# Moving one depthwise tap to TensorE and reordering a software-pipelined scan

## The chip, the cores and the metric

One core of one Trainium2 chip. The metric is device time in microseconds (us) of one execution. An engine executes its own queue strictly in the order written; engines meet only at semaphores. TensorE is PE, VectorE DVE, ScalarE ACT, GpSimd POOL, and SyncE (SP) issues most DMAs.

## The reference, cut to what matters

Input x is (16, 128, 56, 56). Layer 0 is a block with window attention, layer 1 a 3x3 convolution followed by a state-space scan. The parts that the change touches:

```python
# layer 0: depthwise 5x5 on the values, added to the attention output
lepe = _dwconv(v_img, lepe_w, lepe_b).transpose(0, 2, 3, 1)
o = (o + lepe) @ wo_w + wo_b
...
# layer 1: each token run of 8 steps x 16 channels goes through _mamba
xc = silu(causal_conv4(xi)); z = other half of in_proj
dt = softplus(xc-projection); Bm, Cm = other projections of xc
dA = exp(dt * A);  dBx = dt * Bm * xc
h = dA * h + dBx;  y = sum_state(h * Cm)      # scan over 8 steps
out = ((y + D * xc) * silu(z)) @ out_proj
```

A last stage applies group norm, silu and the residual.

## The kernel before, in words

Three programs run one after the other: `layer0`, `sequences`, `normalise`. Each engine's queue is written out by hand.

**layer0** runs 16 images. Per image, the attention loop runs over 25 pairs of windows (p = 0 to 24). For a pair, PE computes scores (L796), DVE takes row maxima (L525), ACT exponentiates (L395), DVE and ACT share the normalisation (L536, L405), PE transposes (L809, L821), ACT evacuates (L414, L422), PE attends (L833). The 5x5 depthwise convolution (25 taps, "lepe") is cut: `PTAP` taps, the last ones, are diagonal matmuls on PE that accumulate in the same PSUM group as the attention output (`convolve`, L851); `VTAP = 25 - PTAP` taps are DVE instructions over one third of an image each (L554), so DVE has 3 x VTAP of them; `PACE` spreads those that remain after the 25 early ones, one or two to a pair. Four pairs form a group; when a group is done DVE adds it to `oacc` (`merge`, L573). `convolve(p)` gives tap i to the step of the group for which `(i + 1) * 4 // (PTAP + 1)` is that step.

**sequences** runs 100 chunks (NCH). A chunk has 32 units k, one per inner channel group. For a unit, PE repeats two rows into PSUM: `repeat_u(k)` into one of three `b_ub` banks and `repeat_dt(k)` into one of two `b_db` banks (both L1609). ACT makes the decay (`decay`, L1357, or L1352 for the four units in `AHEAD`), DVE multiplies by B (`states_in`, L1501) and scans (`recur`, L1516), POOL multiplies a pair of states by C (`products`, L1217) and PE adds eight matmuls for four units into `b_acc` (`add`, L1645). DVE's body is: for each k, `states_in(k + 1)`, `recur(k)`; after k = 8 `gate` of the last chunk (L1492), after k = 10 `front` (L1484), the end of the softplus that makes dt of the next chunk.

The next chunk's inputs are made inside this one. On PE the body goes through steps s = 0 to 31; step s begins with `repeat_u(s + 2)`, which may start when scan s - 1 is done. Then come, at steps set by `if s == ...` and by the table `DECAYS_AT`: `conv_odd` (two fp32 matmul groups, 512 and 384 wide, `b_db` <- `b_wtap`), two `gates` (`b_wze`), `repeat_dt` of units 7 to 20, `add`, two `steps` (`b_misc` <- `b_wdt`, L1597), `skip`, `project`, `project_bc`, `turn`, `conv_even`. ACT's queue at the start of a chunk is: `convolved`, `gates`, a table load, `decay` 7, `stepped` 0 (L1312, reads what `steps` 0 wrote), `decay` 8, `stepped` 1, `decay` 9, two of three softplus parts, `decay` 10, the third, and on. `repeat_dt(k)` waits for `decay(k - 2)`, since the bank is the same. `kept` copies B and C of the next chunk.

The unrolled bodies repeat with a loop jump after each third chunk. `ub` unit numbers below that belong to a chunk count from 0 at its start.

Of the kernel before, what the change touches and what calls it, by code (L numbers as in the profile page):

```python
# [51 lines left out]
def layer0(nc, d, x3_dram, ys_dram):  # L52

    ctx = ExitStack()
    with ctx:
        def sb(name, shape, dt=FP32):
            return ctx.enter_context(nc.sbuf_tensor(name, shape, dt))
# [10 lines left out]

        PTAP = 4
        VTAP = LEPE_TAPS - PTAP
        CUTS = (0, 19, 38, H)
        THIRDS = len(CUTS) - 1
# [48 lines left out]
        wc1 = sb("wc1", [C, 1])  # L123
        wtap = sb("wtap", [C, PTAP, C])

# [818 lines left out]
def sequences(nc, d, ys_dram, xr_dram):  # L944

    ctx = ExitStack()
    with ctx:
# [8 lines left out]
        def sem(name):  # L956
# [10 lines left out]
        QUADS = UNITS // Q  # L967
        DEEP, PDEEP, PARS = 8, 8, 3
        LEAD = 7
        DECAYS_AT = {4: (7, 8), 5: (9,), 6: (10,), 8: (11,), 9: (12,), 10: (13, 14), 11: (15, 16), 12: (17, 18),  # L970
                     13: (19, 20)}


# [106 lines left out]
        def before_end(n, left):  # L1080

            return not isinstance(n, int) or n + left < NCH
# [169 lines left out]
        def _(act):  # L1252
# [75 lines left out]
            def kept(n, par, x):  # L1328

                act.wait_ge(s_bp, ONE + 2 * n + x + 1)  # L1330
                if not early(n, 3):
                    act.wait_ge((s_bk, s_pm)[x], ONE + (PLAIN, PAIRS)[x] * n - 2 * (PLAIN, PAIRS)[x])
                    if x == 0:
                        act.wait_ge(s_sb, ONE + len(AHEAD) * n - 2 * len(AHEAD))
                nc.scalar.activation((bn, cn)[x][:, par, :], misc[:, :], ACT.Copy).then_inc(s_bn, 1)
# [11 lines left out]
            def decay(n, k):  # L1347
                act.wait_ge(s_dr, unit(n, k))
                if k in AHEAD:
                    if not is_first(n):  # L1350
                        act.wait_ge(s_sc, unit(n - 1, k))
                    nc.scalar.activation(own(k), db[k % 2][:, :], ACT.Copy).then_inc(s_a, 1)  # L1352
                    return
                if not (is_first(n) and k < DEEP):
                    act.wait_ge(s_sc, unit(n, k - DEEP))
                q, e = channel(k)
                nc.scalar.activation(later(dA[:, k % DEEP, :]), later(db[k % 2][:, :]), ACT.Exp,  # L1357
                                     scale=negA[:, 8 * q + e:8 * q + e + 1]).then_inc(s_a, 1)
# [37 lines left out]
            def body(n, par):  # L1396
                first, more = is_first(n), before_end(n, 1)
                nxt = (par + 1) % 3
                if more:
                    convolved(n + 1, nxt)  # L1400
                    gates(n + 1, nxt)
                    exp_set()
                decay(n, 7)
                if more:
                    stepped(n + 1, 0)
                decay(n, 8)
                if more:
                    stepped(n + 1, 1)
                decay(n, 9)
                if more:  # L1410
                    softplus(n + 1, 0)
                    softplus(n + 1, 1)
                decay(n, 10)
                if more:
                    softplus(n + 1, 2)
                for k in range(11, 17):
                    decay(n, k)
                if more:
                    high(0, n + 1)
                for k in range(17, 20):  # L1420
                    decay(n, k)
                if more:
                    high(1, n + 1)
                decay(n, 20)
                if not first:
                    evac(n - 1)
                decay(n, 21)
                if more:
                    middle(0, n + 1)
                decay(n, 22)  # L1430
                decay(n, 23)
                decay(n, 24)
                if more:
                    kept(n + 1, nxt, 0)
                decay(n, 25)
                decay(n, 26)
                if more:
                    middle(1, n + 1)
                decay(n, 27)
                if before_end(n, 2):  # L1440
                    reorder(n + 2)
                for k in range(28, 32):
                    decay(n, k)
                    if k == 28 and more:
                        kept(n + 1, nxt, 1)
                    if k == 29:
                        decay_in_place(n, par, 24)
                    if k == 31:
                        decay_in_place(n, par, 26)
                if before_end(n, 2):  # L1450
                    turned(n + 2)
                if more:
                    decay(n, UNITS)
                    decay(n, UNITS + 1)
                decay_in_place(n, par, 28)
                if more:
                    for k in range(UNITS + 2, UNITS + 4):
                        decay(n, k)
                decay_in_place(n, par, 30)
                if more:  # L1460
                    for k in range(UNITS + 4, UNITS + LEAD):
                        decay(n, k)
# [5 lines left out]
        def _(dve):  # L1468
# [53 lines left out]
            def body(n, par):  # L1522
                more = before_end(n, 1)
                for k in range(UNITS):
                    if k + 1 not in AHEAD and (k + 1 < UNITS or more):
                        states_in(n, par, k + 1)
                    recur(n, par, k)
                    if k == 8 and not is_first(n):
                        gate(n - 1, (par - 1) % 3)
                    if k == 10 and more:  # L1530
                        front(n + 1)

            chunks(dve, body)
# [3 lines left out]
        def _(pe):  # L1537
# [36 lines left out]
            def conv_odd(n, k):  # L1574
                if k == 0 and not is_first(n):
                    pe.wait_ge(s_a, unit(n - 1, 6))
                m = pairs(db[0], wtap[:, 1 - k], k, k == 0, k == 1)
                if k == 1:
                    m.then_inc(s_x, 1)

            def gates(n, h):
                if h == 1:
                    pe.wait_ge(s_xe, ONE + 2 * n + 1)
                elif not is_first(n):
                    pe.wait_ge(s_a, unit(n - 1, 5))
                pairs((db[1], misc)[h], wze[:, h], 0, True, True).then_inc(s_z, 1)
# [96 lines left out]
            def body(n, par):  # L1683
                first, more = is_first(n), before_end(n, 1)
                nxt = (par + 1) % 3
                for s in range(UNITS):
                    if s + 2 < UNITS or more:
                        repeat_u(n, par, s + 2)

                    if s == 0 and more:  # L1690
                        conv_odd(n + 1, 0)
                    if s == 1 and more:
                        conv_odd(n + 1, 1)
                    if s == 2 and more:
                        gates(n + 1, 0)
                    if s == 3 and more:
                        gates(n + 1, 1)
                    for k in DECAYS_AT.get(s, ()):
                        repeat_dt(n, par, k)
                    if s >= 14 and (s + 7 < UNITS or more):  # L1700
                        repeat_dt(n, par, s + 7)

                    if s in (4, 7) and not first:
                        add(n - 1, 5 + s // 3)
                    if s >= 11 and s % 4 == 3:
                        add(n, s // 4 - 2)
                    if s == 5 and more:
                        steps(n + 1, nxt, 0)
                    if s == 6 and more:
                        steps(n + 1, nxt, 1)  # L1710
                    if s in (9, 10):
                        skip(n, par, s - 9)
                    if s in (12, 13) and not first:
                        if more:
                            project(n - 1, s - 12, s_pre, ONE + 2 * n + 4)
                        else:
                            project(n - 1, s - 12, s_bn, ONE + 2 * n + 2)
                    if s == 17 and more:
                        if first:
                            project_bc(n + 1, nxt, 0, s_pre, ONE + 2 * n + 4)  # L1720
                        else:
                            project_bc(n + 1, nxt, 0, s_oe, ONE + n)
                    if s == 21 and more:
                        project_bc(n + 1, nxt, 1, s_bn, ONE + 2 * n + 3)
                    if s == 24 and before_end(n, 2):
                        turn(n + 2)
                    if s in (25, 28, 30) and before_end(n, 2):
                        conv_even(n + 2, (25, 28, 30).index(s))

            chunks(pe, body)  # L1730
            add(NCH - 1, 6)
# [259 lines left out]
```

## Time and profile before

| what | value |
|---|---|
| median of 3 runs | 10379.68 us (10379.57 to 10392.65) |
| profiled execution | 10379.57 us, span 10377.5 us |
| DVE busy | 8804.0 us (85% of the span) |
| PE busy | 8302.5 us (80%), granted clock 0.925 of full speed on average |
| ACT, POOL busy | 6518.4 us (63%), 6399.7 us (62%) |

A timeline row gives start, duration, engine, line, operation, out<-in, how many instructions were merged, and in brackets the idle time of the engine before it with the work that ended it. Idle time in brackets is the thing to look for: it names who was late. The granted clock (PEclk) of a stretch says what share of full speed TensorE had.

### The profile page before, as it was taken

The numbers are of one execution on the slowest core, as the hardware profiler recorded it, in microseconds if no ns is written. First come the engines' busy times: TensorE is split into PE (matmuls) and PEld (weight loads), VectorE is DVE, ScalarE is ACT, GpSimd is POOL, SyncE is SP. The second block draws the span as 40 slices with busy tenths as digits, with TensorE's granted clock in tenths as the row PEclk, the third lists the DMA queues.
The fourth block names the chain that finished last, engine by engine and source line by source line (L and its number), as shares of the span: only waits on it lengthen the run. The fifth ranks groups of instructions, "written<-read, shape, count | busy, mean of one in ns | idle before, by whom it ended". The sixth has DMA issues, their size and how long they took to land. (4 is left out here: it accounts for less than half of the span.)

```text
span 10377.5 us, 200007 instructions
## 1 busy us (share of the span) xinstructions
PE 8302.5 (80%) x61242; PEld 3543.2 (34%) x61242; DVE 8804.0 (85%) x10615; ACT 6518.4 (63%) x12597; POOL 6399.7 (62%) x4046
## 2 busy tenths in 40 slices
PE   6999999999889998777777777777777777777760
PEld 3555555555555554222222222222222222222210
DVE  7777777777777775999999999999999999999984
ACT  5666666666666665666666666666666666666643
POOL 3222222222323321889888888898988989888870
PEclk9999999999999998899999999999999999999975
DMA  2222332222333332111111111111111111111129
GB/s 69 70 70 70 77 74 70 70 70 70 77 78 76 76 75 54 35 37 39 34 41 35 35 40 34 38 38 34 42 34 37 39 34 41 35 36 40 34 56 267
DMA packets 855791, 590.87 MB, mean 57 GB/s; under 512 B 621424, under 2 KB 725872, under 8 KB 848464
## 3 DMA queue, kind: packets, MB, share of 16 engines
q1 hardware_dynamic: 751440, 423.61, 17.7%
q0 software_dynamic: 49152, 100.76, 2.7%
q10 hardware_dynamic: 54016, 51.91, 1.6%
q8 instruction: 599, 9.81, 0.4%
q14 instruction: 584, 4.78, 0.2%
HBM read 109.27 MB, written 103.81 MB: 21 GB/s over the span
## 5 line engine op out<-in xcount | busy, mean ns | idle before, releaser
L1217 POOL TENSOR_TENSOR b_hh<-b_hh,b_cn 128x1024 f32<-128x1024 f32 x1600 | 3742.3, 2362 | 365.0 <-DVE b_hh L1516 364.1
L1516 DVE TENSOR_TENSOR_SCAN b_hh<-b_dA,b_ub 128x512 f32<-128x512 f32 x2800 | 3360.9, 1203 | 0.0
L278 POOL DMA_DIRECT2D kvsel<-kv x1536 | 1104.9, 722 | 2814.8 <-issue 2413.4
L1357 ACT ACTIVATE b_dA<-b_db,b_negA 128x448 f32<-128x448 f32 x2800 | 1731.0, 633 | 847.5 <-PE b_db L1609 815.7
L1501 DVE TENSOR_TENSOR b_ub<-b_ub,b_bn 128x512 f32<-128x512 f32 x2800 | 1891.5, 676 | 276.0 <-PE b_ub L1609 258.5
L1609 PE MATMUL b_ub<-b_rows,b_pick 96*64 96x512 bf16 x6400 | 1367.5, 424 | 927.4 <-DVE b_hh L1516 843.3
L1609 PEld LDWEIGHTS b_ub<-b_rows,b_pick 96*64 96x64 bf16 x6400 | 359.5, 108 | 3145.8 <-DVE b_hh L1516 2407.2
L1609 PE MATMUL b_db<-b_rows,b_pick 96*64 96x512 bf16 x6400 | 1198.5, 395 | 257.1 <-ACT b_dA L1357 256.7
L554 DVE SCALAR_TENSOR_TENSOR oacc<-vpad,vec,oacc 128x1064 f32<-128x1064 f32 (+1 forms) x982 | 1257.5, 1301 | 11.5
L1645 PE MATMUL b_acc<-b_hh,b_gather 64*32 64x512 f32 x12800 | 952.6, 654 | 36.0 <-POOL b_hh L1217 34.5
L769 PE MATMUL upper<-x3pad,wconv 128*128 128x448 f32 x2016 | 821.8, 549 | 0.0
L395 ACT ACTIVATE prob<-score,nmax 128x256 f32<-128x256 f32 (+1 forms) x1600 | 738.4, 483 | 130.2 <-issue 86.4
L525 DVE TENSOR_REDUCE nmax<-score 128x2 f32<-128x512 f32 (+1 forms) x800 | 513.1, 682 | 112.7 <-PE score L796 112.5
L809 PE MATMUL turn<-ident,prob 128*128 128x128 f32 (+1 forms) x3200 | 433.9, 280 | 160.7 <-ACT prob L405 154.7
L1516 DVE TENSOR_TENSOR_SCAN b_hh<-b_ub,b_su 128x512 f32<-128x512 f32 x400 | 485.7, 1214 | 67.9 <-POOL b_su L1224 52.2
L769 PEld LDWEIGHTS upper<-x3pad,wconv 128*128 128x128 f32 x2016 | 388.0, 194 | 380.5 <-issue 379.6
L1609 PEld LDWEIGHTS b_db<-b_rows,b_pick 96*64 96x64 bf16 x6400 | 368.7, 110 | 434.2 <-ACT b_dA L1357 377.2
L1224 POOL TENSOR_TENSOR b_su<-b_su,b_bn 128x512 f32<-128x512 f32 x400 | 511.0, 1278 | 1.1 <-ACT b_su L1352 1.0
L588 DVE SCALAR_TENSOR_TENSOR x<-xpad,vec,x 128x3136 f32<-128x3136 f32 x136 | 472.9, 3477 | 0.9
L602 DVE TENSOR_TENSOR xn<-score,rstd 128x448 f32<-128x448 f32 x119 | 74.0, 622 | 467.7 <-ACT rstd L381 466.5
L809 PEld LDWEIGHTS turn<-ident,prob 128*128 128x128 f32 (+1 forms) x3200 | 363.2, 145 | 280.2 <-issue 268.2
L851 PE MATMUL upper<-vpad,wtap 128*128 128x384 f32 (+6 forms) x1536 | 449.6, 415 | 0.0
(190 smaller groups left out, 13505.3 us busy)
## 6 DMA issues: line engine op xcount, KB each, us to landing
b_rows<-b_term SPq DMA_DIRECT2D x2400, 64.0 KB, 2.0
kvsel<-kv SPq DMA_DIRECT2D x1600, 64.0 KB, 2.2
kvsel<-kv POOLq DMA_DIRECT2D x1536, 64.0 KB
xpad<-in_x SPq DMA_DIRECT2D x18, 1568.0 KB, 10.7
ys<-ysb ACTq DMA_DIRECT2D x16, 1600.0 KB, 9.4
b_yc<-ys SPq DMA_DIRECT2D x100, 256.0 KB, 2.7
xr<-b_xo SPq DMA_DIRECT2D x100, 256.0 KB, 2.7
x<-x3pad SPq DMA_DIRECT2D x16, 1568.0 KB, 18.2
```

The costliest lines, as they stand in the source:

```text
L278: eng.dma_start(kvsel[:, slot, j, :, WPIX * t:WPIX * (t + 1)].unsqueeze(1), kv[:, bass.ds(at[t], 1), :, :]).then_inc((s_kv, s_kg)[j][slot] ...
L395: nc.scalar.activation(prob[rows(p), u, h], score[rows(p), h, 0:TOPK * WPIX], ACT.Exp, bias=nmax[rows(p), u, h:h + 1], accum_out=psums[row ...
L525: nc.vector.tensor_reduce(out=nmax[rows(p), u, h:h + 2], in_=score[rows(p), h:h + 2, 0:TOPK * WPIX], axis=AXX, op=ALU.max, negate=True).th ...
L554: nc.vector.scalar_tensor_tensor(out=oacc[:, lo:up, :], in0=src, scalar=v("lepe_w", k), in1=oacc[:, lo:up, :], op0=ALU.mult, op1=ALU.add). ...
L769: m = nc.tensor.matmul(bank[6 + (s + 1) % 2][:, 0:STRIP], wconv[:, k], x3pad[:, 1 + WS * s + dy:1 + WS * (s + 1) + dy, 1 + dx:1 + dx + W], ...
L809: m = nc.tensor.transpose(turn[:, 2 * h + c, rows(p)], prob[rows(p), u, h, C * c:C * (c + 1)], ident[rows(p), rows(p)])
L1217: nc.gpsimd.tensor_tensor(out=now, in0=now, in1=cn[:, par, :].unsqueeze(1).broadcast_to([C, 2, HT]), op=ALU.mult).then_inc(s_pm, 1)
L1357: nc.scalar.activation(later(dA[:, k % DEEP, :]), later(db[k % 2][:, :]), ACT.Exp, scale=negA[:, 8 * q + e:8 * q + e + 1]).then_inc(s_a, 1)
L1501: nc.vector.tensor_tensor(out=here[:, :], in0=here[:, :], in1=bn[:, (par + k // UNITS) % 3, :], op=ALU.mult).then_inc(s_bk, 1)
L1516: nc.vector.tensor_tensor_scan(hh[:, k // 2 % PDEEP, HT * (k % 2):HT * (k % 2 + 1)], rate, new, 0.0, ALU.mult, ALU.add).then_inc(s_sc, 1)
L1609: m = nc.tensor.matmul(out[MH * h:MH * (h + 1), :], pick[:, e], rows[:, x, (par + k // UNITS) % 3, q, HT * h:HT * (h + 1)], start=True, st ...
L1645: m = nc.tensor.matmul(acc[32 * q:32 * q + 32, HT * h:HT * (h + 1)], gather[MH * h:MH * (h + 1), e], hh[MH * h:MH * (h + 1), k // 2 % PDEE ...
```

## The change

`PTAP` goes from 4 to 5, so PE makes one tap more and DVE three instructions fewer per image. In `sequences`, items of the PE queue change their steps: both `conv_odd` stand at s = 0, the gates at 1 and 2, units 7 to 10 of `repeat_dt` one step earlier, unit 11 at 7, the first `add` of the last chunk at 3, `steps` at 4 and 5, `project_bc` at 16 and 17, `conv_even` at 25, 26 and 28. DVE's `front` follows unit 9 in place of unit 10. ACT's two `kept` move ahead of decays 24 and 25.

```diff
-        PTAP = 4
+        PTAP = 5
-        DECAYS_AT = {4: (7, 8), 5: (9,), 6: (10,), 8: (11,), 9: (12,), ...
+        DECAYS_AT = {3: (7, 8), 4: (9,), 5: (10,), 7: (11,), 9: (12,), ...
                 decay(n, 23)
+                if more:
+                    kept(n + 1, nxt, 0)
                 decay(n, 24)
                 if more:
-                    kept(n + 1, nxt, 0)
+                    kept(n + 1, nxt, 1)
...
-                    if k == 28 and more:
-                        kept(n + 1, nxt, 1)
...
-                    if k == 10 and more:
+                    if k == 9 and more:
                         front(n + 1)
...
                     if s == 0 and more:
                         conv_odd(n + 1, 0)
+                        conv_odd(n + 1, 1)
                     if s == 1 and more:
-                        conv_odd(n + 1, 1)
+                        gates(n + 1, 0)
                     if s == 2 and more:
-                        gates(n + 1, 0)
-                    if s == 3 and more:
                         gates(n + 1, 1)
...
-                    if s in (4, 7) and not first:
-                        add(n - 1, 5 + s // 3)
+                    if s in (3, 7) and not first:
+                        add(n - 1, 6 + s // 4)
+                    if s == 4 and more:
+                        steps(n + 1, nxt, 0)
                     if s == 5 and more:
-                        steps(n + 1, nxt, 0)
-                    if s == 6 and more:
                         steps(n + 1, nxt, 1)
...
-                    if s == 17 and more:
+                    if s == 16 and more:            # project_bc(.., 0, ..)
-                    if s == 21 and more:
+                    if s == 17 and more:            # project_bc(.., 1, ..)
-                    if s in (25, 28, 30) and before_end(n, 2):
-                        conv_even(n + 2, (25, 28, 30).index(s))
+                    if s in (25, 26, 28) and before_end(n, 2):
+                        conv_even(n + 2, (25, 26, 28).index(s))
```

On PE, steps 5 to 7 of a chunk of `sequences` before. `b_ub<-b_rows` is `repeat_u`, `b_db<-b_rows` is `repeat_dt`, `b_wdt` is `steps`, `b_gather` is `add`:

```order
L1609 MATMUL b_ub<-b_rows,b_pick 64x512 x2
L1624 REGISTER_ALU
L1609 MATMUL b_db<-b_rows,b_pick 64x512 x2
L1593 REGISTER_ALU
L1597 MATMUL b_misc<-b_xc,b_wdt 128x512
L1609 MATMUL b_ub<-b_rows,b_pick 64x512 x2
L1624 REGISTER_ALU
L1609 MATMUL b_db<-b_rows,b_pick 64x512 x2
L1597 MATMUL b_misc<-b_xc,b_wdt 128x512
L1609 MATMUL b_ub<-b_rows,b_pick 64x512 x2
L1640 REGISTER_ALU
L1645 MATMUL b_acc<-b_hh,b_gather 32x512 x8
```

The same place now, steps 4 to 7:

```order
L1609 MATMUL b_ub<-b_rows,b_pick 64x512 x2
L1624 REGISTER_ALU
L1609 MATMUL b_db<-b_rows,b_pick 64x512 x2
L1593 REGISTER_ALU
L1597 MATMUL b_misc<-b_xc,b_wdt 128x512
L1617 REGISTER_ALU
L1609 MATMUL b_ub<-b_rows,b_pick 64x512 x2
L1624 REGISTER_ALU
L1609 MATMUL b_db<-b_rows,b_pick 64x512 x2
L1597 MATMUL b_misc<-b_xc,b_wdt 128x512
L1609 MATMUL b_ub<-b_rows,b_pick 64x512 x4
L1624 REGISTER_ALU
```

The rows look alike, but the `repeat_u` rows are those of units 7, 8, 9 before and 6, 7, and 8 with 9 now: each `repeat_u` stands one `steps` later than it did.

At a chunk's start PE had (b_wtap into b_db is `conv_odd`, b_wze `gates`) and has now:

```order
 L1576 REGISTER_ALU
 L1564 MATMUL b_db<-b_yT,b_wtap 128x512
-L1617 REGISTER_ALU
-L1609 MATMUL b_ub<-b_rows,b_pick 64x512 x2
 L1564 MATMUL b_db<-b_yT,b_wtap 128x384
 L1617 REGISTER_ALU
```

`repeat_u` of unit 3 left its place between the two convolution matmuls and stands behind both.

## Rows read from the trace of the kernel before

**Rows 1.** Page, groups: busy us, mean ns | idle before.
```profile
PE 8302.5 (80%) x61242; PEld 3543.2 (34%) x61242; DVE 8804.0 (85%) x10615; ACT 6518.4 (63%) x12597; POOL 6399.7 (62%) x4046
...
L554 DVE SCALAR_TENSOR_TENSOR oacc<-vpad,vec,oacc 128x1064 f32<-128x1064 f32 (+1 forms) x982 | 1257.5, 1301 | 11.5
...
L851 PE MATMUL upper<-vpad,wtap 128*128 128x384 f32 (+6 forms) x1536 | 449.6, 415 | 0.0
```

**Rows 2.** Busy time by stretch: one image, six chunks, a chunk's start.
```profile
core 0: us, PE busy (x) PEld busy (x) DVE busy (x) ACT busy (x) POOL busy (x), PEclk, DMA share, GB/s
1846.40:2095.50 249.10, 226.61 (x1907) 130.30 (x1908) 187.14 (x257) 164.15 (x403) 69.03 (x96) 0.96 0.30 73
7015.00:7369.60 354.60, 279.19 (x1836) 87.24 (x1836) 335.38 (x374) 225.91 (x362) 316.94 (x151) 0.92 0.15 37
7112.00:7124.00 12.00, 10.29 (x46) 2.87 (x46) 11.19 (x13) 5.78 (x9) 12.00 (x7) 0.86 0.00 1
```

**Rows 3.** Waits, 4800 to 9800 us: total us, times, longest.
```profile
DVE b_ub L1501 <- PE b_ub L1609: 200.5, 281, 2.3
...
DVE b_hh L1516 <- POOL b_su L1224: 44.7, 85, 0.5
```

**Rows 4.** Instructions of L1492 (all) and conv_odd (4800 to 9800): ns min/median/max.
```profile
L1492 DVE TENSOR_TENSOR b_ym<-b_acc,b_zs x100: 1197/1199/1224, 4232.6 to 10070.2; 128x1024 f32<-128x1024 f32 x100
...
L1564 PE MATMUL b_db<-b_yT,b_wtap x340: 486/847/1223, 4811.7 to 9782.9; 128*128 128x512 f32 x85, 128*128 128x384 f32 x85
```

**Rows 5.** DVE timeline: multiplies of unit 9, then units 7, 8, 9.
```profile
7074.55 0.70 DVE L1501 TENSOR_TENSOR b_ub<-b_ub,b_bn 128x512 f32<-128x512 f32 x1 [1.02 <-PE b_ub L1609]
...
7127.71 0.67 DVE L1501 TENSOR_TENSOR b_ub<-b_ub,b_bn 128x512 f32<-128x512 f32 x1
...
7129.42 0.67 DVE L1501 TENSOR_TENSOR b_ub<-b_ub,b_bn 128x512 f32<-128x512 f32 x1
...
7131.43 0.70 DVE L1501 TENSOR_TENSOR b_ub<-b_ub,b_bn 128x512 f32<-128x512 f32 x1 [0.22 <-PE b_ub L1609]
```

**Rows 6.** PE timeline of that chunk's start.
```profile
7116.58 1.96 PE L1645 MATMUL b_acc<-b_hh,b_gather 64*32 64x512 f32 x16
7118.47 0.64 PE L1609 MATMUL b_ub<-b_rows,b_pick 96*64 96x512 bf16 x2
7119.04 1.13 PE L1564 MATMUL b_db<-b_yT,b_wtap 128*128 128x512 f32 x2
...
7120.43 0.91 PE L1564 MATMUL b_db<-b_yT,b_wtap 128*128 128x384 f32 x2
...
7123.06 1.12 PE L1564 MATMUL b_misc<-b_yT,b_wze 128*128 128x512 f32 x2
...
7125.20 1.09 PE L1645 MATMUL b_acc<-b_hh,b_gather 64*32 64x512 f32 x16
...
7126.82 0.41 PE L1609 MATMUL b_db<-b_rows,b_pick 96*64 96x512 bf16 x2 [0.19 <-ACT b_dA L1357]
7127.16 1.12 PE L1597 MATMUL b_misc<-b_xc,b_wdt 128*128 128x512 f32 x2
...
7129.59 0.41 PE L1609 MATMUL b_db<-b_rows,b_pick 96*64 96x512 bf16 x2 [0.97 <-ACT b_dA L1357]
7129.93 1.13 PE L1597 MATMUL b_misc<-b_xc,b_wdt 128*128 128x512 f32 x2
7130.98 0.41 PE L1609 MATMUL b_ub<-b_rows,b_pick 96*64 96x512 bf16 x2
```

**Rows 7.** ACT timeline of the same stretch.
```profile
7124.84 1.28 ACT L1306 ACT_TABLE_LOAD   x1
7126.14 0.63 ACT L1357 ACTIVATE b_dA<-b_db,b_negA 128x448 f32<-128x448 f32 x1
7128.32 0.69 ACT L1312 ACTIVATE b_pre<-b_misc,b_vp 128x512 f32<-128x512 f32 x1 [1.55 <-PE b_misc L1597]
7128.91 0.63 ACT L1357 ACTIVATE b_dA<-b_db,b_negA 128x448 f32<-128x448 f32 x1
```

**Rows 8.** DVE timeline in the attention loop: three merges of a group.
```profile
1889.95 0.75 DVE L573 TENSOR_TENSOR oacc<-upper,oacc 128x448 f32<-128x448 f32 x2
...
1906.42 0.76 DVE L573 TENSOR_TENSOR oacc<-upper,oacc 128x384 f32<-128x384 f32 x2
...
1924.07 0.75 DVE L573 TENSOR_TENSOR oacc<-upper,oacc 128x320 f32<-128x320 f32 x2
```

More of the change, by code:

```diff
@@ L969, in sequences @@
         LEAD = 7
-        DECAYS_AT = {4: (7, 8), 5: (9,), 6: (10,), 8: (11,), 9: (12,), 10: (13, 14), 11: (15, 16), 12: (17, 18),
+        DECAYS_AT = {3: (7, 8), 4: (9,), 5: (10,), 7: (11,), 9: (12,), 10: (13, 14), 11: (15, 16), 12: (17, 18),
                      13: (19, 20)}
```

## Prediction

> **What bounds the kernel now.** I read the page first: DVE is the busiest engine, PE next [rows 1], but an average over two unlike layers says little, so I split the span. One image of layer 0 takes 249.1 us and there PE is the fuller engine, 226.6 us against 187.1 [rows 2]. Six chunks of `sequences` take 354.6 us, DVE busy 335.4 of them, with POOL at 316.9 [rows 2]. The reader should see there that DVE bounds the chunks: it idles 19.2 us in six, 3.2 us a chunk. The 100 gates run from 4232.6 to 10070.2 us, so a chunk takes 5837.6 / 99 = 59.0 us and a microsecond in each is worth 99 us [rows 4].
>
> Next I read the waits. Over 4800 to 9800 us (5000 / 59.0 = 84.7 chunks) DVE waits 200.5 us for PE's `repeat_u`, 2.4 us a chunk, and 44.7 us for POOL's own-state product, 0.53 us a chunk [rows 3]. Then I asked where in a chunk the first of these lies. It recurs at the multiply of unit 9: 1.02 us in one chunk, 0.22 in the next [rows 5]. The PE and ACT timelines show why, and this chain is the heart of the matter:
>
> - PE ends the second `gates` matmul, ACT evacuates it and loads a table (from 7124.84), then runs decay 7 (7126.14) [rows 7].
> - PE's `repeat_dt(9)` waits for decay 7 (7126.82), then `steps` 0 (7127.16) [rows 6].
> - ACT waits 1.55 us for it, copies (7128.32), runs decay 8 (7128.91) [rows 7].
> - PE's `repeat_dt(10)` waits 0.97 us for decay 8 (7129.59), then `steps` 1 (7129.93), and only then `repeat_u(9)` at 7130.98 [rows 6]. DVE's multiply of unit 9 follows at 7131.43, 0.22 us late [rows 5].
>
> PE executes in order, so a `repeat_u` behind a waiting `repeat_dt` is late for DVE although nothing that it needs is missing.
>
> **The change part by part.**
>
> *The start of the chunk on PE.* The chain ahead of `steps` 1 keeps all of its members. What leaves it is one `repeat_u`, that of unit 5, which now stands behind the second `gates`; a repeat's place is worth 0.34 us (7129.59 to 7129.93) [rows 6]. So the chain ends 0.34 us earlier, and `repeat_u` behind `steps` 1 would start at 7130.98 - 0.34 = 7130.64. The `add` that moves from step 4 to 3 takes 1.09 us [rows 6] beside the ACT part of the chain (evacuation, table load 1.28 us, decay 7) [rows 7]: it is hidden there now as before.
>
> But the `repeat_u` behind it is now that of unit 8. DVE took unit 8 at 7129.42, without waiting, and takes a unit each 1.71 us (7127.71 to 7129.42) [rows 5]. From PE's start to DVE's start there are 7131.43 - 7130.98 = 0.45 us [rows 5, 6]. So:
>
> - new multiply of unit 8, with all times counted in this chunk: 7130.64 + 0.45 = 7131.09, where it was 7129.42 (+1.67).
> - new multiply of unit 9: 7131.09 + 1.71 = 7132.80, where it was 7131.43: **+1.37 us**.
>
> The new wait replaces the old one, so the net does not depend on how long the old one was, as long as there was one: in chunks with 1.02 us it is the same 1.71 - 0.34. A smaller wait arises ahead of it: `repeat_u(3)` stands behind the 384-wide convolution (0.91 us, its place some 0.84) and comes about half a microsecond too late for DVE. It is inside the 1.37, since it only takes from the wait at unit 8.
>
> *What is given back.* `front` after unit 9: its input, the third softplus part, was done before unit 10 and moves 0.34 us earlier still, so DVE doesn't wait, and the work of DVE is the same. POOL gets dt earlier relative to the scans, but its later work waits for ACT copies that stand behind decays 16 and 21, and these are tied to the scans by `repeat_u`. POOL's wait of 0.53 us a chunk [rows 3] could vanish: the relief is between 0 and 0.53. I take 0.2, nearer to nothing, since ACT's part moves with the scans. The two `kept` and `project_bc` run at steps in which PE and ACT idle for DVE; POOL and DVE need B and C only in the next chunk. They cost nothing there. If their cover were gone, a `project_bc` of some 1.03 us of PE would delay one `repeat_u`. `conv_even` at 26 and 28 delays `repeat_u` of unit 29 by some 0.4 us, hidden behind POOL's waits at units 28 and 30.
>
> Net per chunk 1.37 - 0.2 = 1.17; times 99 = **+116 us**, with ends at 1.37 - 0.53 = 0.84 (+83) and 1.37 (+136).
>
> *PTAP.* DVE loses 3 of its 63 tap instructions per image, at most 1.30 us each by mean [rows 1]: 3 x 1.3 x 16 = 62 us at most. PE gains a tap: the four taps took 449.6 us in all [rows 1], so one takes 112 us, 7.0 us an image, without the last small group. Between merges there are 16.47 us where the pace gives DVE 6 taps and 17.65 where it gives 7 [rows 8]; the new pace gives 5 or 6. That speaks for 1.2 us less in about half the groups, 3 us an image. But the fifth tap makes one step in each group hold two taps, about 1.1 us between the scores and the transposes, and PE is the fuller engine of an image [rows 2]; where DVE has one tap instruction it is then waiting for the scores. I count 6 times 1.1 us added, some 3 us of it hidden. Together about 0.6 us longer an image: **+10 us**. Ends: -62 (all of DVE's part shows, none of PE's) and +60 (half of PE's 112 shows).
>
> Sum: 10379.6 of the profiled execution (its span 10377.5 and 2.1 around it; the median of the runs is 10379.7, the same) + 116 + 10 = 10505.
>
> **The rivals.**
>
> *Slower clock.* At the chunk's end PE waits for DVE again and again; `conv_even` moves away from step 30, and so takes away what PE had to do there. In the stretch around a chunk's start the granted clock is 0.86 [rows 2], a mix of the two levels of 1.2 and 2.4 GHz, and the `add` at 7116.58 takes 1.96 us where the one at 7125.20 takes 1.09 [rows 6]. `conv_odd` has a median of 847 ns between 486 and 1223 [rows 4], so about half of the chunks start slow. If all did, four matmuls lose some 0.25 us each over the mean and the chain about 0.85 us: 99 x 0.85 = 84 more, 10590.
> The Trainium skill ("TensorE: Matmul & The Clock Gate", part 1, the HAM clock gate) says that the throttled clock is the default and activity releases it. By that rule less work ahead of the start is bad; the trace agrees so far that the slow `add` follows PE's waits for DVE.
>
> *Faster clock, on the other side.* If instead the moved work lets PE reach the chunk's start at full speed, the `add` costs 0.87 less (1.96 - 1.09) and `conv_odd` is always fast, 0.85 less: 1.72 against 1.37. From 1.37 us on, this decides for faster. The chunk gains 0.35 + 0.2, 55 us, and the lighter DVE in layer 0 perhaps 30: 10295. For it: chunks differ already. Against it: the change adds nothing to PE in steps 29 to 31.
>
> *Given back in full.* The `add` alone gets fast (0.87) and POOL's wait goes (0.53): 1.37 - 1.40 is nothing, and the result is within 0.2%, 10380. This needs POOL to gain on the scans, and I found ACT and PE tied to them.
>
> **How the numbers follow.** Forecast 0.68; slower clock 0.12; full return 0.09; faster clock 0.11. About 0.2% (21 us) is what a measurement of this kernel can tell from no change. Slower: 0.68 + 0.12, the forecast's own ends being 10400 (+83 - 62) and 10576, and little of it within 0.2%: 0.80. Same 0.09, faster 0.11. The range leaves out the two low rivals, and holds most of the slow clock: 10395 to 10610.
>
> **What would show it.** Right: in the new trace the multiply of unit 8 waits for PE's `repeat_u` by 1 us or more and that of unit 9 not at all; PE's order there is `repeat_dt(10)` waiting for ACT, `steps`, `repeat_u`; the gates stand 60.2 us apart on average; DVE's waits for `repeat_u` rise from 2.4 to about 3.6 us a chunk. An image stays near 249 us with DVE less busy by 3.7 and PE more by 7. Wrong: chunks of 59 us or less; `repeat_u` of unit 8 on time because the chain began more than a microsecond earlier (look at the duration of the `add` ahead of the chunk's start); or an image that differs by more than 4 us.

## The result: 1.8% slower, and the profile after

The changed kernel takes 10568.08 us (median of four runs, 10556.45 to 10581.08) against 10379.62 us (10378.56 to 10392.65): 1.0179 times, with a 95% interval of 1.0162 to 1.0197, or +188 us. The forecast was +125 us, 10505. Its sign and most of its size came out; the profile says that a good part of the reasons did not.

The profiled execution took 10566.67 us. Its page, to be read beside [rows 1]:

```profile
span 10564.6 us, 200712 instructions
PE 8593.4 (81%) x61658; PEld 3655.3 (35%) x61658; DVE 8682.6 (82%) x10568; ACT 6501.9 (62%) x12597; POOL 6485.6 (61%) x4046
PEclk9999999999999998888888898988888889888885
...
L525 DVE TENSOR_REDUCE nmax<-score 128x2 f32<-128x512 f32 (+1 forms) x800 | 513.9, 684 | 211.3 <-PE score L796 210.8
L851 PE MATMUL upper<-vpad,wtap 128*128 128x384 f32 (+5 forms) x1920 | 551.6, 419 | 0.0
```

DVE works 121.4 us less than in [rows 1] and still ends later, so it idles more. PE is busier by 290.9 us, of which the fifth tap is only 551.6 - 449.6 = 102.0: much of the rest is the same matmuls at a lower clock (the slices of `PEclk` read 8 through most of the chunks, and the mean granted clock of the execution is 0.899, where it was 0.925).

Where the 187.1 us between the two profiled spans lie follows from two instructions that recur, the gate of a chunk and an instruction that occurs once an image:

```profile
L1492 DVE TENSOR_TENSOR b_ym<-b_acc,b_zs x100: 1197/1198/1225, 4302.1 to 10271.5; 128x1024 f32<-128x1024 f32 x100
L639 DVE MATCH_VALUE_LOAD ix<-mx,lg x17: 83/83/83, 122.3 to 4144.2; 49x8 f32 x17
```

- Chunks: (10271.5 - 4302.1) / 99 = 60.30 us, where [rows 4] give 58.97. That is +131.8 us in all.
- Ahead of the first gate: 4302.1 - 4232.6 = +69.5 us. Nearly all of it is layer 0, whose image takes (4144.2 - 122.3) / 16 = 251.4 us; the kernel before has 247.2 by the same count.
- Behind the last gate: 293.1 instead of 307.3 us, -14.2.

The waits between 4900 and 9900 us show what the chunks lose. Columns are as in [rows 3]:

```profile
DVE b_ub L1501 <- PE b_ub L1609: 435.3, 393, 2.6
```

The groups of the same stretch (columns of [rows 1]):

```profile
L1217 POOL TENSOR_TENSOR b_hh<-b_hh,b_cn 128x1024 f32<-128x1024 f32 x1316 | 3154.6, 2415 | 407.9 <-DVE b_hh L1516 407.5
L1484 DVE SCALAR_TENSOR_TENSOR b_pre<-b_pre,b_sp 128x1024 f32<-128x1024 f32 x83 | 99.5, 1198 | 0.0
```

And `conv_odd` there (columns of [rows 4]):

```profile
L1564 PE MATMUL b_db<-b_yT,b_wtap x328: 486/592/1223, 4943.1 to 9859.5; 128*128 128x512 f32 x82, 128*128 128x384 f32 x82
```

DVE's waits for `repeat_u` went from 200.5 [rows 3] to 435.3 us, 5.2 a chunk where I had forecast 3.6. `front` (L1484) takes 1198 ns; more on it below. And `conv_odd` at the start of the chunk has a median of 592 ns where [rows 4] have 847: the chunk's start has become faster in most chunks, not slower.

The DVE timeline of one chunk, its last units and the first units of the next, shows where the waits are:

```profile
7050.22 0.70 DVE L1501 TENSOR_TENSOR b_ub<-b_ub,b_bn 128x512 f32<-128x512 f32 x1 [1.65 <-PE b_ub L1609]
7053.48 0.70 DVE L1501 TENSOR_TENSOR b_ub<-b_ub,b_bn 128x512 f32<-128x512 f32 x1 [0.33 <-PE b_ub L1609]
...
7072.02 0.70 DVE L1501 TENSOR_TENSOR b_ub<-b_ub,b_bn 128x512 f32<-128x512 f32 x1 [0.23 <-PE b_ub L1609]
...
7078.31 1.20 DVE L1484 SCALAR_TENSOR_TENSOR b_pre<-b_pre,b_sp 128x1024 f32<-128x1024 f32 x1
```

The third line is the multiply of unit 8, where I had forecast a wait of a microsecond or more: it waits 0.23 us. The large new wait is at unit 27, followed by one at unit 29. Ahead of them PE did this:

```profile
7038.41 1.09 PE L1645 MATMUL b_acc<-b_hh,b_gather 64*32 64x512 f32 x16
...
7041.27 0.41 PE L1609 MATMUL b_ub<-b_rows,b_pick 96*64 96x512 bf16 x2 [1.08 <-DVE b_hh L1516]
...
7044.69 0.64 PE L1609 MATMUL b_ub<-b_rows,b_pick 96*64 96x512 bf16 x2 [0.76 <-DVE b_hh L1516]
...
7045.68 1.96 PE L1645 MATMUL b_acc<-b_hh,b_gather 64*32 64x512 f32 x16
...
7048.57 1.12 PE L1556 MATMUL b_misc<-b_ident,b_yr 128*128 128x128 f32 x4
```

Between 7036 and 7045 us PE has, apart from one `add`, step after step two small repeats and then about a microsecond of waiting for DVE's scan. Then the repeats go from 0.41 to 0.64 us and the `add` from 1.09 to 1.96: the engine has fallen from 2.4 to 1.2 GHz. `add` and `turn` at that clock make the next `repeat_u` 1.65 us late. The second half of `project_bc` used to stand in step 21, in the middle of this stretch; both halves now stand ahead of it, in steps 16 and 17. The granted clock of that stretch, and of the start behind it, in the kernel after:

```profile
7040.00:7058.00 18.00, 13.91 (x84) 3.81 (x82) 16.02 (x18) 10.81 (x22) 18.00 (x11) 0.81 0.26 64
7058.00:7070.00 12.00, 10.53 (x64) 3.10 (x64) 12.00 (x15) 7.58 (x10) 12.00 (x6) 1.00 0.00 0
```

The 18 us ahead of the chunk's start in the kernel before:

```profile
7093.00:7111.00 18.00, 13.44 (x110) 4.08 (x110) 17.81 (x21) 11.88 (x22) 18.00 (x11) 1.00 0.39 99
```

The clock is the third number from the end of a row. Before, it is 1.00 ahead of the start and 0.86 at the start [rows 2]; after, 0.81 ahead of it and 1.00 at it. The half-speed stretch has moved from the chunk's start to its steps 23 to 25. It is so in most chunks: of 93 in either trace, the `add` at the start takes more than 1.2 us in 73 before and in none after, and between 4900 and 9900 us unit 27 waits 1.5 us or more in 73 chunks of 82.

### The profile page after: what moved, and what is told of

It reads as the page before. It is cut to its first block and busy times, and to the rows that moved or that the text cites. A ratio compares the mean times of both kernels' runs of the same rounds, so it can differ in the third digit from the quotient of the medians.

```text
span 10564.6 us, 200712 instructions
## 1 busy us (share of the span) xinstructions
PE 8593.4 (81%) x61658; PEld 3655.3 (35%) x61658; DVE 8682.6 (82%) x10568; ACT 6501.9 (62%) x12597; POOL 6485.6 (61%) x4046
## 5 line engine op out<-in xcount | busy, mean ns | idle before, releaser
L1217 POOL TENSOR_TENSOR b_hh<-b_hh,b_cn 128x1024 f32<-128x1024 f32 x1600 | 3833.7, 2414 | 496.0 <-DVE b_hh L1516 495.6
L1609 PE MATMUL b_ub<-b_rows,b_pick 96*64 96x512 bf16 x6400 | 1407.6, 441 | 946.3 <-DVE b_hh L1516 901.3
L1609 PE MATMUL b_db<-b_rows,b_pick 96*64 96x512 bf16 x6400 | 1283.8, 424 | 203.5 <-ACT b_dA L1357 199.8
L554 DVE SCALAR_TENSOR_TENSOR oacc<-vpad,vec,oacc 128x1064 f32<-128x1064 f32 (+1 forms) x934 | 1199.7, 1302 | 11.4
L1645 PE MATMUL b_acc<-b_hh,b_gather 64*32 64x512 f32 x12800 | 1008.5, 692 | 3.0 <-POOL b_hh L1217 3.0
L525 DVE TENSOR_REDUCE nmax<-score 128x2 f32<-128x512 f32 (+1 forms) x800 | 513.9, 684 | 211.3 <-PE score L796 210.8
L851 PE MATMUL upper<-vpad,wtap 128*128 128x384 f32 (+5 forms) x1920 | 551.6, 419 | 0.0
```

The source lines that it names most:

```text
L554: nc.vector.scalar_tensor_tensor(out=oacc[:, lo:up, :], in0=src, scalar=v("lepe_w", k), in1=oacc[:, lo:up, :], op0=ALU.mult, op1=ALU.add). ...
L851: nc.tensor.matmul(gathering(k)[:, WPIX * at:WPIX * (at + c1 - c0)], wtap[:, i], vpad[:, WS * r + dy:WS * (r + 1) + dy, WS * c0 + dx:WS * ...
L1217: nc.gpsimd.tensor_tensor(out=now, in0=now, in1=cn[:, par, :].unsqueeze(1).broadcast_to([C, 2, HT]), op=ALU.mult).then_inc(s_pm, 1)
L1609: m = nc.tensor.matmul(out[MH * h:MH * (h + 1), :], pick[:, e], rows[:, x, (par + k // UNITS) % 3, q, HT * h:HT * (h + 1)], start=True, st ...
L1645: m = nc.tensor.matmul(acc[32 * q:32 * q + 32, HT * h:HT * (h + 1)], gather[MH * h:MH * (h + 1), e], hh[MH * h:MH * (h + 1), k // 2 % PDEE ...
```

## The experiments

The gates (L1492) of every run give its chunk, counted as in [rows 4]. "Before" ran again beside each group of runs, at 10385 to 10395 us, and each ratio is against that.

**The two layers apart.** The kernel before with the fifth tap alone, and with all edits of `sequences` and four taps.

```
-        PTAP = 4
+        PTAP = 5
```

> The kernel before with PTAP = 5 alone. Prices-from-the-profile theory (A): an image in the new kernel takes 251.4 us against 247.2, so 4.1 x 16 = +66 us (ratio 1.0064) come from here. Prediction's theory (B): +10 us (1.001), and the 66 us between the images of the two profiles would be something else.

> The kernel before with all edits of sequences and PTAP = 4. Theory A: the chunk goes from 58.97 to 60.30 us as in the new kernel, +132 us less what is gained behind the last chunk, so +120 to +132 (1.012). Theory B: +178 (1.017), the whole loss less 10.

```profile
L1492 DVE TENSOR_TENSOR b_ym<-b_acc,b_zs x100: 1197/1198/1225, 4274.6 to 10137.5; 128x1024 f32<-128x1024 f32 x100
```

```profile
L1492 DVE TENSOR_TENSOR b_ym<-b_acc,b_zs x100: 1197/1198/1225, 4245.3 to 10133.8; 128x1024 f32<-128x1024 f32 x100
```

Those are the gates of the first kernel and of the second. The tap alone: 10438.77 us, 1.0042 (1.0026 to 1.0059), +44; an image 249.5 us, a chunk 59.22. `sequences` alone: 10434.18 us, 1.0040 (1.0026 to 1.0054), +40; an image 248.1 us, a chunk 59.48. Each is slower, and their sum, 84 us, is less than half of the 188. The whole once more:

> The changed kernel itself once more, beside the others on one chip, since its two halves alone cost 44 and 40 us and the whole 188. Sum theory: the halves add and the first chip was unlike, about +85 us (1.008). Interaction theory: the whole is worse than its halves on any chip, +170 to +200 (1.018).

10553.91 us, 1.0163 (1.0134 to 1.0192), a chunk 60.33: the size is real. Its image takes 250.0 us, where the first profile of the same kernel gave 251.4. What is left over is taken up below.

**The head and the tail of the chunk.** The head: `DECAYS_AT`, `conv_odd`, `gates`, `add` and `steps` as changed. The tail: `project_bc` in steps 16 and 17, `kept`, and `conv_even` in 25, 26 and 28.

> The kernel before with only the start of the chunk rearranged on PE (conv_odd, gates, repeat_dt 7 to 11, add, steps one step earlier); front stays behind unit 10, the end of the chunk is as before. Chain theory (the prediction's): the repeat_u behind steps 1 is that of unit 8, +1.2 to +1.4 us a chunk, +120 to +136 us (1.012 to 1.013). Clock theory: the head costs little by itself, since in the new kernel unit 8 waits only 0.2 us in two of three chunks, and the loss lies at units 27 and 29 behind half-speed matmuls: within 30 us of before.

> The kernel before with only the end of the chunk rearranged (project_bc at 16 and 17 with the two kept, conv_even at 25, 26, 28). Clock theory: PE has nothing but repeats and one add in steps 18 to 23, runs at half speed at steps 23 to 25 and makes units 27 and 29 wait 1.7 and 0.9 us: +100 us or more (1.010), with a faster chunk start. Chain theory: nothing here, within 20 us of before.

The head alone: 10433.73 us, 1.0038 (1.0024 to 1.0052), a chunk 59.38, +0.41. Here the multiply of unit 8 does wait, 0.6 to 1.0 us in most chunks, and that of unit 3 up to 2.0. The tail alone: 10453.66 us, 1.0058 (1.0041 to 1.0074), a chunk 59.55, +0.58. Its new waits are at units 27 and 29 (1.6 and 0.9 us on average). I had costed the tail at nothing, and it is the dearer half.

**Which edit of the tail.** The changed kernel with `project_bc` back in steps 17 and 21 and `kept` back too.

```
-                    if s == 16 and more:
+                    if s == 17 and more:
...
-                    if s == 17 and more:
+                    if s == 21 and more:
                         project_bc(n + 1, nxt, 1, s_bn, ONE + 2 * n + 3)
```

> The changed kernel with project_bc back at steps 17 and 21 and the two kept back behind decays 24 and 28 (PTAP 5, head, front, conv_even as changed). Clock theory: PE has project_bc at step 21 again, stays at full speed through steps 23 to 25, the waits of units 27 and 29 go, and the chunk returns to 59.3 or less: 80 us or more below the changed kernel. Chain theory: project_bc stands where PE idles, so no difference from the changed kernel (within 20 us).

Its gates, and `conv_odd` between 4900 and 9900 us:

```profile
L1492 DVE TENSOR_TENSOR b_ym<-b_acc,b_zs x100: 1198/1199/1225, 4292.6 to 10162.8; 128x1024 f32<-128x1024 f32 x100
```

```profile
L1564 PE MATMUL b_db<-b_yT,b_wtap x336: 486/847/1223, 4932.8 to 9875.9; 128*128 128x512 f32 x84, 128*128 128x384 f32 x84
```

10473.83 us, 80 less than the changed kernel on the same chip (10553.91); a chunk 59.29. The wait at unit 27 is gone, and unit 8 now waits 0.95 to 1.03 us in most chunks, about what I had forecast for it. `conv_odd` is back at its median of 847 ns: the start is slow again. So the moved `project_bc`, together with the two `kept`, made the wait at unit 27, and it is also what freed the chunk's start. No run moves the two `kept` alone; they are ACT's, and the next run removes the wait with them still moved.

**Is it the clock?** If so, PE work that computes nothing new should help. In steps 18, 20, 21 and 22 of the kernel with the changed tail, the two matmuls of `repeat_dt` are issued four times over; they write the same values to the same place.

```
-            def repeat(out, x, par, k, done):
+            def repeat(out, x, par, k, done, again=0):
...
-                for h in range(2):
+                for h in (0, 1) * (again + 1):
...
-                        repeat_dt(n, par, s + 7)
+                        repeat_dt(n, par, s + 7, 3 if s in (18, 20, 21, 22) else 0)
```

> The kernel of e4_tail (project_bc, kept and conv_even moved, +59 us) in which repeat_dt of steps 18, 20, 21 and 22 makes its two matmuls four times instead of once; the same values are written, PE only works more where it idled for DVE. Clock theory: the clock stays full to step 25, the waits of units 27 and 29 vanish and the time falls to that of the kernel before or below it (0.995 to 1.001), although PE does 24 matmuls more a chunk. Chain theory or any theory of work moved onto a busy PE: the same as e4_tail or slower (1.006 or more).

PE of the kernel with the changed tail, then of the filled one, at the same place of a chunk:

```profile
7074.94 0.64 PE L1609 MATMUL b_ub<-b_rows,b_pick 96*64 96x512 bf16 x2 [1.09 <-DVE b_hh L1516]
7075.94 1.96 PE L1645 MATMUL b_acc<-b_hh,b_gather 64*32 64x512 f32 x16
7078.83 1.12 PE L1556 MATMUL b_misc<-b_ident,b_yr 128*128 128x128 f32 x4
```

```profile
7056.57 0.41 PE L1609 MATMUL b_ub<-b_rows,b_pick 96*64 96x512 bf16 x2 [0.44 <-DVE b_hh L1516]
7057.12 1.09 PE L1645 MATMUL b_acc<-b_hh,b_gather 64*32 64x512 f32 x16
7058.69 0.66 PE L1556 MATMUL b_misc<-b_ident,b_yr 128*128 128x128 f32 x4
```

10387.57 us, 0.9999 (0.9989 to 1.0009): the tail's whole loss of 0.58% is gone, with the order of the work left as the change has it. `add` and `turn` are at full speed, and unit 27 waits no more. The start of the chunk has gone back to what it was in the kernel before (`conv_odd` between 4900 and 9900 us):

```profile
L1564 PE MATMUL b_db<-b_yT,b_wtap x336: 486/847/1222, 4944.3 to 9855.3; 128*128 128x512 f32 x84, 128*128 128x384 f32 x84
```

The `add` at the start is slow in 73 of 93 chunks, as in the kernel before. So this kernel has the slow stretch of the kernel before, its mean granted clock (0.925) and its time, though its tail has the changed order. This is the run that settles the tail: its cost is the clock.

The same on the kernel before, whose slow stretch is the chunk's start (`repeat_dt` three times over in steps 28, 29 and 30):

> The kernel before in which repeat_dt of steps 28, 29 and 30 makes its two matmuls three times instead of once. Clock theory: PE reaches the chunk's start at full speed, add takes 1.09 instead of 1.96 us, the waits at units 2 and 3 vanish and that at unit 9 shrinks: 30 to 80 us faster (0.992 to 0.997). Chain theory: nothing gained, since DVE is served in time there, or slower by the work added.

Its gates:

```profile
L1492 DVE TENSOR_TENSOR b_ym<-b_acc,b_zs x100: 1198/1199/1225, 4252.7 to 10028.1; 128x1024 f32<-128x1024 f32 x100
```

10328.25 us, 0.9942 (0.9925 to 0.9958), a chunk 58.34: more work for PE, and faster than the kernel before. The Trainium skill ("TensorE: Matmul & The Clock Gate", part 1, the HAM clock gate) says that the throttled clock is the default and that activity releases it; these two runs agree, at -0.62 and -0.63 us a chunk.

**The chain and `front`, over a fast start.** With the clock held up, the chain of the forecast can be measured by itself: the filled kernel with the head, and the filled kernel with `front` at unit 9.

```
-                    if k == 10 and more:
+                    if k == 9 and more:
                         front(n + 1)
```

> The kernel of e8_before_filled (PE kept busy in steps 28 to 30, 0.994 of before) with the head rearranged as in e3_head. The chunk starts at full speed in both, so what is left is the chain. Chain theory: unit 8 now stands behind steps 1 and e8's wait of 0.2 us at unit 9 becomes one that ends 1.7 - 0.34 us later, +1.2 to +1.4 us in each chunk against e8, ratio 1.005 to 1.008. Clock theory: e3's 39 us came from the slow conv_odd ahead of unit 3, which is gone here, so within 25 us of e8 (0.993 to 0.997).

> The kernel of e8_before_filled with only front moved to unit 9. Prediction's account: DVE's work is the same and POOL's wait ahead of scan 30 shrinks by 0 to 0.5 us a chunk: 0 to 50 us less than e8 (0.989 to 0.994). Rival: front before POOL's products delays POOL or changes nothing: 0.994 or a little more.

The head over it: 10363.9 us, 0.9977 (0.9967 to 0.9986), a chunk 58.90, which is +0.56 on 58.34. The chain is there (unit 8 waits 0.61 to 0.63 us in half of the chunks and 1.03 or more in the rest), at less than half of the price of 1.37. `front` over it: 10272.34 us, 0.9891 (0.9875 to 0.9908), a chunk 57.77, -0.57. That is faster than both kernels of this case. The wait that I had thought `front` would relieve, DVE's for POOL's own-state product, is the same without it and with it (4900 to 9900 us):

```profile
DVE b_hh L1516 <- POOL b_su L1224: 45.2, 85, 0.5
```

```profile
DVE b_hh L1516 <- POOL b_su L1224: 45.5, 86, 0.6
```

The timeline of this last run, DVE and POOL:

```profile
7082.68 1.20 DVE L1484 SCALAR_TENSOR_TENSOR b_pre<-b_pre,b_sp 128x1024 f32<-128x1024 f32 x1
7082.84 3.25 POOL L1217 TENSOR_TENSOR b_hh<-b_hh,b_cn 128x1024 f32<-128x1024 f32 x1 [0.81 <-DVE b_hh L1516]
```

and of the kernel before:

```profile
7080.84 1.88 DVE L1484 SCALAR_TENSOR_TENSOR b_pre<-b_pre,b_sp 128x1024 f32<-128x1024 f32 x1
7079.29 2.35 POOL L1217 TENSOR_TENSOR b_hh<-b_hh,b_cn 128x1024 f32<-128x1024 f32 x1 [3.31 <-DVE b_hh L1516]
```

Behind unit 9 `front` starts 0.16 us ahead of POOL's multiply and takes 1.20 us, and POOL's takes 3.25. Behind unit 10 it starts while POOL is at work, and takes 1.88, with POOL's at 2.35. It is so in each of the 97 chunks counted in either trace. DVE bounds the chunk, so 0.68 us less for DVE is worth more than 0.9 us more for POOL: it would be 0.68 x 99 = 67 us, of which 56 were measured (10328.25 - 10272.34). Some of the rest went into a longer wait of DVE for `add`, 32.5 us between 4900 and 9900 against 11.1.

**The tap in its two halves.** PE with five taps and DVE with all of its 21; then PE with four and DVE with 20.

```
-        PTAP = 4
-        VTAP = LEPE_TAPS - PTAP
+        PTAP = 5
+        VTAP = 21
+        PBASE = LEPE_TAPS - PTAP
```

The second has `PTAP = 4` and `VTAP = 20`.

> Layer 0 alone: PE makes five taps, DVE keeps its 63 instructions (the fifth tap is counted twice, so the output is not the reference's). If PE's part sets the price (PE is the fuller engine of an image), this costs as much as PTAP = 5 did or a little more: +45 to +80 us (1.004 to 1.008), and DVE's saving was worth next to nothing. If DVE binds too, it costs clearly more than PTAP = 5, by 30 us or more.

> Layer 0 alone: PE makes four taps, DVE 60 instructions, so tap 20 is left out of the output. The prediction's account: DVE bounds the groups of the attention loop with 7 tap instructions, so each image gains some 3 us, -30 to -55 us (0.995 to 0.997). Rival: PE and ACT bound the loop anyway, and within 15 us of before.

The instruction that occurs once an image, in the first and in the second:

```profile
L640 DVE MATCH_VALUE_LOAD ix<-mx,lg x17: 83/83/83, 117.9 to 4141.9; 49x8 f32 x17
```

```profile
L640 DVE MATCH_VALUE_LOAD ix<-mx,lg x17: 83/83/83, 117.7 to 4053.0; 49x8 f32 x17
```

PE's tap alone: 10471.82 us, 1.0077 (1.0059 to 1.0094), +86, an image 251.5 us. DVE's lighter load alone: 10352.14 us, 0.9969 (0.9957 to 0.9982), -33, an image 246.0 us. Together 53, where the tap edit itself measured 44. Not all of the 86 us is layer 0. By the traces the image of the first kernel is 4.3 us longer than that of the kernel before, 69 us in 16, of the tap's 102 us of PE, and another 28 us lie in the chunks (59.25 against 58.97). The image of the second is 1.2 us shorter, 20 us in 16, of the 62 that DVE saves. These are single traces, and the image of one and the same layer 0 takes 247.2 to 248.3 us with four taps in those of this case, 249.5 to 251.4 with five. Against 248.3 the two would be 51 and 37 us.

## Why the prediction held in sign and size, and where it failed

The time fell in the range on the slower side, and the chunk grew by 1.33 us where I had 1.17. That agreement is largely luck: I had 1.37 for the head, which alone costs 0.41, nothing for the tail, which costs 0.58, -0.2 for `front`, which gives 0.57, and no term at all for the 0.82 that comes on top once the fifth tap is there. The misses happen to cancel.

- **Unit 8 late by the chain: forecast +1.37, measured +0.56** (head over the filled kernel) or +0.41 (head alone). The mechanism is real, the term was sized at more than twice its worth. I let the chain end only 0.34 us earlier, for the repeat that left it, as if nothing in the chain waited for DVE. But it does. PE in a fast start of the filled kernel, `conv_odd`, the three repeats behind it that wait for DVE's scans, and `repeat_u(9)`; then DVE's multiply of unit 9:

```profile
5004.14 1.13 PE L1564 MATMUL b_db<-b_yT,b_wtap 128*128 128x512 f32 x2
...
5006.83 0.41 PE L1609 MATMUL b_ub<-b_rows,b_pick 96*64 96x512 bf16 x2 [0.38 <-DVE b_hh L1516]
...
5008.54 0.41 PE L1609 MATMUL b_ub<-b_rows,b_pick 96*64 96x512 bf16 x2 [0.25 <-DVE b_hh L1516]
...
5010.25 0.41 PE L1609 MATMUL b_ub<-b_rows,b_pick 96*64 96x512 bf16 x2 [0.25 <-DVE b_hh L1516]
...
5016.79 0.41 PE L1609 MATMUL b_ub<-b_rows,b_pick 96*64 96x512 bf16 x2
```

```profile
5017.24 0.70 DVE L1501 TENSOR_TENSOR b_ub<-b_ub,b_bn 128x512 f32<-128x512 f32 x1 [0.22 <-PE b_ub L1609]
```

The filled kernel with the head, where the same repeats wait for nothing, `conv_odd` and `repeat_u(8)` (merged with `repeat_u(9)`), and DVE's multiply of unit 8:

```profile
5171.08 1.77 PE L1564 MATMUL b_db<-b_yT,b_wtap 128*128 128x512 f32 x4
...
5182.43 0.62 PE L1609 MATMUL b_ub<-b_rows,b_pick 96*64 96x512 bf16 x4
```

```profile
5182.88 0.70 DVE L1501 TENSOR_TENSOR b_ub<-b_ub,b_bn 128x512 f32<-128x512 f32 x1 [0.62 <-PE b_ub L1609]
```

These are rows of one chunk from each trace. From `conv_odd` to the repeat behind `steps` 1 there are 12.65 us in the first and 11.35 in the second: the chain is 1.30 us shorter, 0.88 of it in waits for the scans and 0.34 in the repeat. With 1.30 in place of 0.34 my own sum gives 1.71 - 1.30 = 0.41, and the wait went from 0.22 to 0.62. In the changed kernel itself the wait is 0.23 us in two chunks of three. The full clock at its start is not all of that, since the filled kernel with the head has 0.62 at a full clock. There the `add` at the chunk's start waits 0.45 us for POOL, so that the chain starts later; in the changed kernel, where DVE was late at units 27 and 29 and POOL had time to catch up, it waits for nothing.

- **`project_bc` and `kept` "cost nothing there": wrong, and the main miss in the reasons.** The tail costs +0.58 us a chunk. I looked for what the moved `project_bc` would delay, and not for what it had kept up: beside one `add` it was PE's only large piece of work in a stretch of waits, and behind the stretch come `add` and `turn` in front of a `repeat_u` that DVE needs.
- **The two rivals of the clock, slower (0.12) and faster (0.11): half of each happened.** The start of the chunk runs at 1.00 in most chunks, as the faster one said, and unit 8 hardly waits. The slower one had every chunk start slow, which did not come; a slow stretch did come, at another place. My "about half of the chunks start slow" was too low as well: the `add` there is slow in 73 of 93. The faster kernel that I had bound to it did not follow, because the same move put the half-speed stretch ahead of unit 27. I had watched `conv_even` for the clock; it was `project_bc` (with the two `kept`, which no run separates from it).
- **"The work of DVE is the same" for `front`: wrong**, by 0.68 us a chunk in the change's favour. The relief that I had priced at 0.2 did not come from `front`: DVE's wait for POOL's own-state product is 45.2 us without it and 45.5 with it (above). In the changed kernel that wait is gone, but it is gone with the tail alone too, where `front` has not moved: DVE then waits at units 27 and 29 instead.
- **The tap: forecast +10 us with ends -62 and +60, measured +44 alone**, and an image +4.2 us in the first profile of the whole (67 us over 16), +2.8 in the second. My own mark was "an image that differs by more than 4 us", and only the first is past it. The term was mis-sized, and mainly on DVE's side. For PE I had 3.6 us an image (6.6 less 3 hidden), and its tap alone measured 3.2 to 4.3. For DVE I had 3 us saved, and its lighter load alone measured 1.2 to 2.3. So the two did not nearly cancel. The timeline of the attention loop of the changed kernel shows the step that I had named, DVE waiting for the scores:

```profile
1916.48 0.76 DVE L573 TENSOR_TENSOR oacc<-upper,oacc 128x448 f32<-128x448 f32 x2
...
1933.24 0.76 DVE L573 TENSOR_TENSOR oacc<-upper,oacc 128x384 f32<-128x384 f32 x2
...
1947.42 1.29 DVE L525 TENSOR_REDUCE nmax<-score 128x2 f32<-128x512 f32 x2 [0.88 <-PE score L796]
1951.16 0.76 DVE L573 TENSOR_TENSOR oacc<-upper,oacc 128x320 f32<-128x320 f32 x2
```

The merges are 16.76 and 17.92 us apart, no closer than the 16.47 and 17.65 of [rows 8], though DVE has 6 taps in each where it had 6 and 7. Its waits for scores are 210.8 us in all in the page after (above); in the page before they were 112.5:

```profile
L525 DVE TENSOR_REDUCE nmax<-score 128x2 f32<-128x512 f32 (+1 forms) x800 | 513.1, 682 | 112.7 <-PE score L796 112.5
```

PE is the fuller engine of the image, so I should have counted less of DVE's saving.

**What stays open: why the whole exceeds its parts.** Head +0.41, tail +0.58 and `front` -0.57 make +0.42, and all three together measured +0.51; that closes. But with the tap, which touches nothing in the chunks, they make +1.33 and +1.36. The chunks of both kernels run through the same patterns; some have a further half-speed stretch early in the chunk, and the one at its end then also covers `conv_even` in steps 25 and 26. PE of such a chunk of the changed kernel:

```profile
5471.55 1.96 PE L1645 MATMUL b_acc<-b_hh,b_gather 64*32 64x512 f32 x16
...
5476.47 2.08 PE L1564 MATMUL b_misc<-b_yT,b_wtap 128*128 128x512 f32 x2
...
5479.47 1.65 PE L1564 MATMUL b_misc<-b_yT,b_wtap 128*128 128x384 f32 x2
```

There `conv_even` takes 2.08 and 1.65 us (elsewhere 1.12 and 0.91), unit 29 waits 2.64 us, and the chunk takes 61.4 us, where many without such a wait take 57.1 to 58.9. Waits of over 2.3 us occur 35 times in the changed kernel, 33 in its repetition and 16 with `sequences` alone. In the changed kernel the chunks with such a wait take 63.4 us on average and the others 58.6, and with `sequences` alone nearly the same, 63.5 and 58.7. Nineteen more of them make 19 x 4.7 = 89 us, of the 81 (0.82 x 99) that the two kernels differ by in their chunks. So the surplus is more chunks of the bad pattern. Why the tap makes them more frequent is not shown. The tap alone also lengthens the chunks of the old order, by 0.25, and PE's tap alone by 0.28, DVE's lighter load not at all. And images of one and the same layer 0 differ, as said above. That the clock's state at entry is carried from chunk to chunk would fit; nothing here tests it. Nor did I follow the 14.2 us saved behind the last gate.

## What to carry to other kernels

Before moving work off a stretch where TensorE mostly waits, read the durations of the same small matmul through it (here 0.41 or 0.64 us) and ask what follows at the lower clock and who waits for that; work that looks idle there may be what holds the clock up, and repeated matmuls with the same result can take its place (-0.58% on an unchanged kernel). Ask of every item of a chain whether it waits for the engine that the chain is to serve: taking such items away shortens the chain by the waits too (here 0.88 us beside 0.34). When an edit moves load between two engines, expect a larger share of the cost on the fuller engine (here 51 to 69 us of 102) than of the saving on the other (20 to 37 of 62). A size that agrees with a forecast is no proof of its reasons: look for the wait at the very instruction that was named.

## What the runs showed of the hardware that I had not expected

- TensorE: extra matmuls made a kernel faster, by 0.62 us a chunk in one place and 0.63 in another. Falling to 1.2 GHz makes the 16 matmuls of an `add` 1.96 instead of 1.09 us.
- DVE and POOL: one `scalar_tensor_tensor` of 128x1024 f32 takes 1.20 us when it starts first, and 1.89 when POOL's `tensor_tensor` is already running; the POOL instruction then takes 2.35 us, and 3.25 when it comes second. The Trainium skill ("GPSIMD Engine Reference", section 1, Specifications) says that GpSimd shares its SBUF interfaces with VectorE and contends with instructions that have two SBUF inputs. The rows agree: this is such an instruction. In them the one that starts first keeps its speed, and the other gets the whole delay (0.69 or 0.9 us).
- POOL's L1217 has a mean of 2415 ns in the kernels with `front` at unit 9 and of about 2360 in those without, one slowed instruction in sixteen.
